# Loads of the expert stage issued inside layer 0, and the last routing done batch by batch

## The chip, the cores and the metric

One core of a Trainium2 chip. Its engines run side by side and meet through semaphores: PE (TensorE, matrix products), DVE (VectorE), ACT (ScalarE), POOL (GpSimd) and SP (SyncE, which here only issues transfers). The metric is the device time of one execution in microseconds (us); lower is better. Float32 throughout, but for a few small bfloat16 tiles.

## What is computed

Two decoder layers on 8 batches of 256 tokens with 256 features. Only layer 0 and its experts matter here:

```python
x = x + linear_attention(layernorm(x))                 # layer 0, per batch
x = x + cross_attention(ctx, layernorm(x), mask)       # layer 0, per batch, ctx is 8 x 256 x 512
xf = layernorm(x).reshape(2048, 256)
logits = xf @ w_router + b_router                      # 8 experts
topv, topi = top_k(softmax(logits), 2)
pos = cumsum(onehot(topi)) - 1                         # place in the expert, in order of tokens
keep = pos < 320                                       # capacity of an expert
buf[topi, pos] = xf                                    # 8 x 320 rows, the "slots"
h = gelu(buf @ w1 + b1)                                # 8 experts, 256 -> 1024
out = h @ w2 + b2                                      # 1024 -> 256
y = weighted sum of the two rows out[topi, pos] of each token
```

Layer 1 is a second attention, a mixing-in of `ctx` ("patches": a root-mean-square norm of `ctx` times `g_init`, and a count of patch ends), and a dense mixture of 8 small experts.

## The kernel before

The kernel has three blocks, one after the other: `layer0`, `experts`, `layer1`. Between two blocks stand a barrier of all engines at the end of the block, a clearing of the block's semaphores on SP and a second barrier (`clear`). Each engine has its own instruction list per block, written by hand in order; nothing is scheduled by a planner.

`layer0` runs over 4 pairs of batches (`PAIRS`), the two batches of a pair interleaved, `h` = 0 and 1 (`b` = (pair, h) in the code). At the end of a pair, DVE adds the cross-attention to `x_all`, makes the norm `N3` and writes the normed rows to `routed[h]`. Routing of a pair (on PE `turn_routed`, `router_logits`, `counts`; on DVE `logits`, `choose`, `slots_taken`, `places`; on ACT `routed_turned`, `top_exps`) is laid between the steps of the next pair, except for the last pair, which has nothing beside it: there the steps stand bare at the end of the block, each step for both batches before the next step. `places` gives `slot[h]`, the row numbers; then POOL's `to_slots` scatters the rows: 4 indirect transfers per batch to the internal DRAM tensor `slots`, counted by the semaphores `sent`. `carry`, the number of places already taken, passes from batch to batch. After the last 8 scatters POOL waits for `sent` of both halves and leaves the block. The first weights of the experts (`w1`) are loaded already during the third pair (`load_w1` on SP).

`experts` runs over 4 pairs of experts. Per pair: PE turns the rows (`rows` into `rowsT`), multiplies by `w1` (8 column tiles, `FT`), ACT applies gelu, PE multiplies by `w2`, DVE adds `b2`. Beside it DVE counts patch ends and scales patches by `g_init`, and ACT squares the patches. PE starts with a wait for `rows_in(b)` of batch 0: the bias `b1` and two transfers of rows. The first loads of the block are: on SP `b1` and rows of experts 0 and 1, then `b2` and `w2` of both; on POOL `lens` and `patch` of batches 0 and 1; on ACT `upto`, `g_init`, `decayT`.

Of the kernel before, what the change touches and what calls it, by code (L numbers as in the profile page):

```python
# [14 lines left out]
F32 = mybir.dt.float32  # L15
BF16 = mybir.dt.bfloat16
I32 = mybir.dt.int32
# [5 lines left out]
P = 128  # L23
NB = 8
S = 256
# [80 lines left out]
def decoder(nc, a):  # L106
    with ExitStack() as ctx:
        def sb(name, shape, dt=F32):
            return ctx.enter_context(nc.sbuf_tensor(name, shape, dt))

        def sem(name):
            return ctx.enter_context(nc.semaphore(name))

        g = {}
        bank = [[ctx.enter_context(nc.psum_tensor(f"bank{h}{k}", [P, 512], F32)) for k in range(4)]
                for h in range(2)]
        g["bank"] = bank

        g["x_all"] = sb("x_all", [P, NB * TB, D])
        g["depool_all"] = sb("depool_all", [P, NB * TB, D])  # L120

        g["choice_w"] = sb("choice_w", [P, NB * TB, 2])
        g["choice_row"] = sb("choice_row", [P, NB * TB, 2], U32)
        g["identf"] = sb("identf", [P, P])
        g["identb"] = sb("identb", [P, P], BF16)
        for name, shape in (("qkv_w", [P, DT, 768]), ("attn_out_w", [P, DT, D]), ("win_w", [P, DT, D]),
                            ("gate_w", [P, DT, NE]), ("rope_cos", [P, TB, 512]), ("rope_sin", [P, TB, 512]),
                            ("b_in", [P, D]), ("gate_b", [P, NE]), ("g_res", [P, DT]),
                            ("expert_b", [P, NE, DT]), ("expert_w", [P, DT, NE * D])):
            g[name] = sb("l1_" + name, shape)  # L130
        g["decayT"], g["place"] = sb("decayT", [P, TB, S]), sb("place", [P, TB])
        g["plug_all"] = sb("plug_all", [P, NB, S], BF16)
        g["s_l1"] = sem("layer1_constants_loaded")

        for name, per, first in (("sent", 64, 64), ("p_in", 32, 0), ("got_in", 64, 0)):
            g[name] = HalfSignal([sem(f"{name}{h}") for h in range(2)], per, first)

        g["slots"] = nc.dram_tensor("slots", (NE * CAP, D), F32, kind="Internal").ap()
        g["expert_rows"] = nc.dram_tensor("expert_rows", (NE * CAP, D), F32, kind="Internal").ap()
        g["w1_in"] = HalfSignal([sem(f"w1_loaded{h}") for h in range(2)], 16)  # L140
        with ExitStack() as early:

            g["w1"] = [early.enter_context(nc.sbuf_tensor(f"w1{h}", [P, DT, F], F32)) for h in range(2)]
# [53 lines left out]

def layer0(nc, a, g, used):
    with ExitStack() as ctx:
# [46 lines left out]
        qv_w = sb("qv_w", [P, DT, 512])  # L246
        k_w = sb("k_w", [P, DT, D])
        lin_out_w = sb("lin_out_w", [P, DT, D])
        src_w = sb("src_w", [P, CT, 512])
        tgt_w = sb("tgt_w", [P, DT, D])  # L250
        out_w = sb("out_w", [P, 2 * DT, D])
        router_w = sb("router_w", [P, DT, NE])
        lin_b = sb("lin_b", [P, D])
        val_b = sb("val_b", [P, D])
        out_b = sb("out_b", [P, D])
# [24 lines left out]
        src = sb2("src", [P, CT, S])  # L280
        mask_row, mask_col = sb2("mask_row", [P, S]), sb2("mask_col", [P, TB])
        mask_bias = sb2("mask_bias", [P, S], BF16)
        xk, xq = sb2("xk", [P, DT, S]), sb2("xq", [P, DT, S])
# [136 lines left out]

        @block.gpsimd
        def _(pool):
# [89 lines left out]
            body(PAIRS - 1, False, True)  # L512
            for h in range(2):
                to_slots((PAIRS - 1, h))
# [88 lines left out]
        def _(pe):  # L603
# [256 lines left out]
            for step in (turn_routed, router_logits, counts):  # L860
                for h in range(2):
                    step((PAIRS - 1, h))

        @block.vector
        def _(dve):
# [248 lines left out]
            for step in (logits, choose, slots_taken, places):  # L1114
                for b in last_pair:
                    step(b)


def experts(nc, a, g, used):

    with ExitStack() as ctx:
# [17 lines left out]
        w1, w2 = g["w1"], sb2("w2", [P, FT, D])  # L1139
        b1, b2 = sb2("b1", [P, FT]), sb2("b2", [P, D])  # L1140
        rows, rowsT = sb2("rows", [P, len(SLOTS), D]), sb2("rowsT", [P, DT, CAP])
# [3 lines left out]
        upto = sb("upto", [P, TB, S])  # L1145
        uptob, ones = sb("uptob", [P, TB, S], BF16), sb("ones", [P, P])
        zero = sb("zero", [P, S])
        g_init, mhalf = sb("g_init", [P, D]), sb("mhalf_m", [P, TB])
        lens = sb2("lens", [P, S], I32)
        patch, square = sb2("patch", [P, TB, DC]), sb2("square", [P, TB, DC])  # L1150
# [5 lines left out]
        s_const, s_set, s_cast = sem("experts_constants_loaded"), sem("m_memsets_done"), sem("m_cast")  # L1156
        rows_in = HalfSignal([sem(f"rows_loaded{h}") for h in range(2)], 48)
        w1_in = g["w1_in"]
        w2_in = HalfSignal([sem(f"w2_loaded{h}") for h in range(2)], 32)
# [15 lines left out]
        def _(sp):  # L1175
            def load_rows(n, h):
                got = rows_in.sems[h]
                sp.dma_start(b1[h][:, :], a["L0_ffn_b1C"][bass.ds(n * P, P), :]).then_inc(got, 16)
                sp.dma_start(rows[h][:, 0:2, :], slots[bass.ds(n * CAP, 2 * P), :].rearrange("(t p) d -> p t d", p=P)).then_inc(got, 16)
                sp.dma_start(rows[h][0:CAP - 2 * P, 2, :], slots[bass.ds(n * CAP + 2 * P, CAP - 2 * P), :]).then_inc(got, 16)  # L1180

            def load_second(n, h):
                got = w2_in.sems[h]
                sp.dma_start(b2[h][:, :], a["L0_ffn_b2"][bass.ds(n * D, D)].partition_broadcast(P)).then_inc(got, 16)
                sp.dma_start(w2[h][:, :, :], a["L0_ffn_w2"][bass.ds(n * F, F), :].rearrange("(c p) d -> p c d", p=P)).then_inc(got, 16)

# [5 lines left out]
            for h in range(2):  # L1192
                sp.sem_inc(out_sent.sems[h], out_sent.first)
                load_rows(h, h)
            for h in range(2):
                load_second(h, h)
            for i in range(0, PAIRS - 1):
                for h in range(2):

                    sp.wait_ge(*h_r((i, h)))  # L1200
                    load_rows(i * 2 + (h + 2), h)
                    load_w1(sp, a, g, i * 2 + (h + 2), h)
                for h in range(2):
# [3 lines left out]
                    load_second(i * 2 + (h + 2), h)  # L1207
# [8 lines left out]
        def _(pool):  # L1216
# [5 lines left out]
            def load(n, h):  # L1222
                pool.dma_start(lens[h][:, :], a["patch_lens"][bass.ds(n * S, S)].partition_broadcast(P)).then_inc(p_in.sems[h], 16)
                pool.dma_start(patch[h][:, :, :], a["ctx"][bass.ds(n * S, S), :].rearrange("(t p) d -> p t d", p=P)).then_inc(p_in.sems[h], 16)

            for h in range(2):
                load(h, h)
# [6 lines left out]
            for i in range(0, PAIRS - 1):  # L1234
# [3 lines left out]
                for b in B:  # L1238
# [4 lines left out]
                    load(i * 2 + (b[1] + 2), b[1])  # L1243
# [4 lines left out]
        def _(act):  # L1248
            KT = "(c p) n -> p c n"
# [946 lines left out]
```

## Time and profile before

| | |
|---|---|
| runs | 1113.8, 1115.0, 1122.1 us, median 1115.0 |
| the profiled execution | 1117.7 us, of them 1115.9 us span (first to last instruction) |
| busy | PE 909.7 us (82%), DVE 757.8 (68%), ACT 465.6 (42%), POOL 196.3 (18%) |
| TensorE clock granted, mean | 0.908 of 2.4 GHz |
| `layer0` | 0 to 403.2 us |
| `experts` | 403.2 to 579.3 us |
| `layer1` | 579.3 to 1115.9 us |

Times in rows are us from the first instruction. In rows of the timeline the first number is the start, the second how long the group took; then the engine, the line, the operation, what it writes and what it reads, and in brackets how long the engine was idle before and which instruction ended that. SPq, ACTq and POOLq are instructions of the sequencers, such as the issue of a transfer. PEld is PE's weight load, which overlaps PE.

### The profile page before, as it was taken

To read this page: it belongs to the slowest core of one execution; us is meant where nothing else is said; L and a number is where in the kernel's file an instruction comes from. 1 tells how busy PE (TensorE), PEld (TensorE's weight loads), DVE (VectorE), ACT (ScalarE), POOL (GpSimd) and SP (SyncE) were. 2 spreads that over 40 slices of the span, in tenths; PEclk is the share of its full clock that TensorE was granted. 3 is DMA by queue.
4 is the path that set the end of the run, shared out by engine and by line. 5 is a ranking of instruction groups with operands and counts; after the bars stand their busy time and mean duration, and the time that the engine had idled before them with its cause. 6 is when DMAs were issued, how large, how long until landed. Compare 5 with 4: busy or idle time off the path is not lost. (4 is left out here: it accounts for less than half of the span.)

```text
span 1115.9 us, 21559 instructions
## 1 busy us (share of the span) xinstructions
PE 909.7 (82%) x8056; PEld 704.8 (63%) x8056; DVE 757.8 (68%) x2889; ACT 465.6 (42%) x1270; POOL 196.3 (18%) x262
## 2 busy tenths in 40 slices
PE   7979989988977519999955786987789786998788
PEld 5857767766754407677643665865567565766567
DVE  3587686688678503423426996789957997679954
ACT  3053243334325113223302663656645664556635
POOL 3202140131131131001012301130020401120020
PEclk9999978999986759999987898998999888997999
DMA  7340010030000055356310100010000100000000
GB/s 275 112 166 20 24 44 20 1 123 21 1 8 7 1 149 167 125 185 216 109 38 24 40 3 1 1 58 2 2 1 20 40 3 1 1 20 2 2 1 19
DMA packets 42312, 57.32 MB, mean 51 GB/s; under 512 B 7202, under 2 KB 35409, under 8 KB 41952
## 3 DMA queue, kind: packets, MB, share of 16 engines
q1 hardware_dynamic: 35584, 40.01, 11.1%
q0 software_dynamic: 5248, 14.69, 4.0%
q10 hardware_dynamic: 1376, 1.25, 0.4%
q8 instruction: 63, 1.03, 0.4%
q14 instruction: 41, 0.34, 0.1%
HBM read 45.97 MB, written 11.53 MB: 52 GB/s over the span
## 5 line engine op out<-in xcount | busy, mean ns | idle before, releaser
L1860 PE MATMUL bank<-xnT_b,l_expert_w 128*128 128x256 f32 x512 | 114.7, 381 | 3.7 <-ACT xnT_b L1596 3.7
L1860 PEld LDWEIGHTS bank<-xnT_b,l_expert_w 128*128 128x128 f32 x512 | 95.8, 190 | 16.9 <-ACT xnT_b L1596 4.7
L1812 PE MATMUL bank<-identf,kept 128*128 128x128 f32 x384 | 69.7, 330 | 30.8 <-DVE kept L1986 30.6
L576 ACT ACTIVATE probs<-bank,nmax 128x256 f32<-128x256 f32 x128 | 59.6, 474 | 80.5 <-DVE nmax L1039 80.5
L1633 ACT ACTIVATE exps<-bank,nmax_b 128x256 f32<-128x256 f32 (+7 forms) x256 | 76.1, 384 | 32.9 <-DVE shared L1973 32.8
L1812 PEld LDWEIGHTS bank<-identf,kept 128*128 128x128 f32 x384 | 53.1, 169 | 45.0 <-DVE kept L1986 44.4
L1302 PE MATMUL bank<-rowsT,w 128*128 128x320 f32 x256 | 75.5, 456 | 0.0
L1986 DVE SCALAR_TENSOR_TENSOR kept<-bank,top,exps 128x256 f32<-128x256 f32 (+7 forms) x256 | 72.9, 348 | 2.8 <-ACT exps L1633 2.8
L1973 DVE MATCH_REPLACE8 shared<-top,bank 128x256 f32<-128x256 f32 (+7 forms) x256 | 73.7, 292 | 0.0
L1266 ACT ACTIVATE hid<-bank,b 128x320 f32<-128x320 f32 x64 | 33.7, 527 | 95.1 <-PE bank L1302 95.1
L1596 ACT ACTIVATE shared<-bank 128x512 f32<-128x512 f32 x96 | 56.4, 597 | 40.4 <-PE bank L1812 39.7
L1302 PEld LDWEIGHTS bank<-rowsT,w 128*128 128x128 f32 x256 | 50.7, 201 | 21.5 <-issue 3.3
L1969 DVE MAX8 top<-bank 128x8 f32<-128x256 f32 (+7 forms) x256 | 57.7, 290 | 1.2 <-issue 1.2
L434 POOL TENSOR_TENSOR rstd<-var,mhalf 128x2 f32<-128x2 f32 x24 | 17.5, 728 | 223.0 <-DVE var L174 220.3
L1979 DVE MAX8 top<-shared 128x8 f32<-128x256 f32 (+7 forms) x256 | 56.3, 284 | 0.0
L1312 PE MATMUL bank<-w,hid 128*128 128x256 f32 x256 | 55.9, 379 | 0.0
L1312 PEld LDWEIGHTS bank<-w,hid 128*128 128x128 f32 x256 | 48.6, 190 | 7.1
L1380 DVE TENSOR_TENSOR outr<-bank,b 128x256 f32<-128x256 f32 x16 | 6.8, 424 | 67.6 <-PE bank L1312 67.6
L793 PE MATMUL bank<-identf,probs 128*128 128x128 f32 x256 | 43.3, 318 | 10.1 <-DVE probs L1048 9.6
L793 PEld LDWEIGHTS bank<-identf,probs 128*128 128x128 f32 x256 | 34.6, 164 | 21.8 <-DVE probs L1048 14.7
L1680 ACT ACTIVATE hid_b<-bank,l_expert_b 128x256 f32<-128x256 f32 x96 | 38.6, 478 | 22.7 <-PE bank L1860 22.6
L1036 DVE TENSOR_REDUCE smax<-bank 128x2 f32<-128x512 f32 x64 | 43.8, 684 | 5.8 <-PE bank L783 5.6
(243 smaller groups left out, 1976.9 us busy)
## 6 DMA issues: line engine op xcount, KB each, us to landing
w<-in_L_ffn_w SPq DMA_DIRECT2D x16, 1024.0 KB, 8.1
src<-in_ctxT SPq DMA_DIRECT2D x8, 512.0 KB, 3.4
patch<-in_ctx POOLq DMA_DIRECT2D x8, 512.0 KB, 5.3
slots<-zeros POOLq DMA_DIRECT2D x8, 320.0 KB, 9.0
l_expert_w<-in_L_ffn_expert_wT SPq DMA_DIRECT2D x1, 2048.0 KB, 10.0
rows<-slots SPq DMA_DIRECT2D x8, 256.0 KB, 5.3
expert_rows<-outr SPq DMA_DIRECT2D x8, 256.0 KB, 2.3
y_dram<-y SPq DMA_DIRECT2D x8, 256.0 KB, 2.2
```

What stands on the lines that cost most here:

```text
L576: act.activation(probs[h][:, j, :], bank[h][j // 2][:, (j % 2) * S:(j % 2 + 1) * S], ACT.Exp, bias=nmax[h][:, ch, j:j + 1], scale=XD ** -0 ...
L793: last = pe.transpose(bank[h][j // 2][:, ((j % 2) * TB + s) * P:((j % 2) * TB + s + 1) * P], probs[h][:, j, s * P:(s + 1) * P], identf[:, :])
L1302: last = pe.matmul(bank[h][j % 4][:, 0:CAP], w1[h][:, c, j * P:(j + 1) * P], rowsT[h][:, c, :], start=(c == 0), stop=(c == DT - 1))
L1312: last = pe.matmul(bank[h][t][0:n, 0:D], hid[h][:, j, s0:s0 + n], w2[h][:, j, :], start=(j == 0), stop=(j == FT - 1))
L1596: act.activation(out, psum, ACT.Copy, **kw).then_inc(done, 1)
L1633: last = act.activation(exps[h][:, o:o + n], bank[h][q][:, o % 512:o % 512 + n], ACT.Exp, bias=nmax[h][:, k:k + 1], scale=RD ** -0.5)
L1812: last = pe.transpose(bank[h][q][:, n * P:(n + 1) * P], kept[h][:, o:o + P], identf[:, :])
L1860: last = pe.matmul(bank[h][e % 3][:, o * S:(o + 1) * S], g["expert_w"][:, k, e * D + o * P:e * D + (o + 1) * P], xnT[h][:, k * S:(k + 1) * ...
L1969: dve.max(top1[h][:, k, :], bank[h][o // 512][:, o % 512:o % 512 + n]).then_inc(top1_r.sems[h], 1)
L1973: dve.match_replace(rest[h][:, o:o + n], top1[h][:, k, :], bank[h][o // 512][:, o % 512:o % 512 + n], -3.0e38).then_inc(rest_r.sems[h], 1)
L1979: dve.max(top2[h][:, k, :], rest[h][:, o:o + n]).then_inc(top2_r.sems[h], 1)
L1986: dve.scalar_tensor_tensor(kept[h][:, to:to + n], bank[h][o // 512][:, o % 512:o % 512 + n], top2[h][:, k, TOPK - 9:TOPK - 8], exps[h][:, ...
```

## The change

The SBUF tensors of the first expert turn are allocated before `layer0`, and `layer0` uses them as its own: `w2` holds the weights of its attention, `b2` and `g_init` its biases, `upto` its `tgt_w`, `patch` its `src`, `rows` its `xk` and `mask_row`. So these tensors are alive in layer 0 until the last pair is through its attention, and then dead.

- SP, at the end of its list in `layer0`, waits for the variance of the last norm `N3` of the last batch (by then all readers are through) and issues 9 loads: `b1` twice, `upto`, `b2` and `w2` of both experts, `g_init`, `decayT`. Then it waits for `sent` of both halves and issues the 4 loads of rows. In `experts` none of these stand any more, and ACT issues no loads there.
- POOL waits for the same variance and issues `lens` and `patch` of both batches ahead of the last 8 scatters.
- The last routing is done batch by batch on PE and DVE. ACT's order is as before.

```diff
@@ decoder
+        g["w2_in"] = HalfSignal([sem(f"w2_loaded{h}") for h in range(2)], 32)
+        g["rows_in"] = HalfSignal([sem(f"rows_loaded{h}") for h in range(2)], 48)
+        g["s_experts"] = sem("experts_constants_loaded")
...
+            g["w1"], g["w2"] = late_sb2("w1", [P, DT, F]), late_sb2("w2", [P, FT, D])
+            g["b1"], g["b2"] = late_sb2("b1", [P, FT]), late_sb2("b2", [P, D])
+            g["rows"], g["lens"], g["patch"] = late_sb2("rows", [P, len(SLOTS), D]), late_sb2("lens", [P, S], I32), late_sb2("patch", [P, TB, DC])
...
+def load_rows(sp, g, n, h):
+    rows, slots, got = g["rows"][h], g["slots"], g["rows_in"].sems[h]
+    sp.dma_start(rows[:, 0:2, :], slots[n * CAP:n * CAP + 2 * P, :].rearrange("(t p) d -> p t d", p=P)).then_inc(got, 16)
+    sp.dma_start(rows[0:CAP - 2 * P, 2, :], slots[n * CAP + 2 * P:(n + 1) * CAP, :]).then_inc(got, 16)
...
+def load_patches(eng, a, g, n, h):
+    got = g["p_in"].sems[h]
+    eng.dma_start(g["lens"][h][:, :], a["patch_lens"][n * S:(n + 1) * S].partition_broadcast(P)).then_inc(got, 16)
+    eng.dma_start(g["patch"][h][:, :, :], a["ctx"][n * S:(n + 1) * S, :].rearrange("(t p) d -> p t d", p=P)).then_inc(got, 16)
@@ layer0
+        w2, rows = g["w2"], g["rows"]
+        qv_w = w2[0][:, 0:4, :].rearrange("p (c a) d -> p c (a d)", a=2)
...
@@ layer0, sync
+            sp.wait_ge(*N3["var"]((PAIRS - 1, 1)))
+            for h in range(2):
+                load_b1(sp, a, g, h, h)
+            sp.dma_start(g["upto"][:, :, :], a["c_upto"].rearrange(KT, p=P)).then_inc(g["s_experts"], 16)
+            for h in range(2):
+                load_second(sp, a, g, h, h)
+            sp.dma_start(g["g_init"][:, :], a["L1_xattn_g_init"][0:D].partition_broadcast(P)).then_inc(g["s_experts"], 16)
+            sp.dma_start(g["decayT"][:, :, :], a["c_decayT"].rearrange(KT, p=P)).then_inc(g["s_experts"], 16)
+            for h in range(2):
+                sp.wait_ge(*sent((PAIRS - 1, h)))
+            for h in range(2):
+                load_rows(sp, g, h, h)
@@ layer0, gpsimd
             body(PAIRS - 1, False, True)
+            pool.wait_ge(*N3["var"]((PAIRS - 1, 1)))
+            for h in range(2):
+                load_patches(pool, a, g, h, h)
             for h in range(2):
                 to_slots((PAIRS - 1, h))
@@ layer0, tensor
-            for step in (turn_routed, router_logits, counts):
-                for h in range(2):
-                    step((PAIRS - 1, h))
+            for h in range(2):
+                turn_routed((PAIRS - 1, h))
+                router_logits((PAIRS - 1, h))
+            for h in range(2):
+                counts((PAIRS - 1, h))
@@ layer0, vector
-            for step in (logits, choose, slots_taken, places):
-                for b in last_pair:
-                    step(b)
+            for b in last_pair:
+                logits(b)
+                choose(b)
+                slots_taken(b)
+                places(b)
@@ experts, sync
-                load_rows(h, h)
-            for h in range(2):
-                load_second(h, h)
@@ experts, gpsimd
-            for h in range(2):
-                load(h, h)
@@ experts, scalar
-            act.dma_start(upto[:, :, :], a["c_upto"].rearrange(KT, p=P)).then_inc(s_const, 16)
-            act.dma_start(g_init[:, :], a["L1_xattn_g_init"][0:D].partition_broadcast(P)).then_inc(s_const, 16)
-            act.dma_start(decayT[:, :, :], a["c_decayT"].rearrange(KT, p=P)).then_inc(s_const, 16)
```

DVE's list at the end of `layer0`, before the change: the steps go through both batches in turn (the digit at a name is the batch).

```order
L874 TENSOR_TENSOR logit0<-bank00,router_b 128x16
L874 TENSOR_TENSOR logit1<-bank10,router_b 128x16
L882 MAX top0<-logit0 128x8 x2
...
L895 TENSOR_TENSOR ohb0<-oneh0 128x16
L882 MAX top1<-logit1 128x8 x2
...
L895 TENSOR_TENSOR ohb1<-oneh1 128x16
L901 TENSOR_TENSOR taken0<-bank00,carry 128x16
...
L924 CAST slot0<-slotf0 128x4
```

The same place with the change:

```order
L924 TENSOR_TENSOR logit0<-bank00,router_b 128x16
L932 MAX top0<-logit0 128x8 x2
...
L945 TENSOR_TENSOR ohb0<-oneh0 128x16
L951 TENSOR_TENSOR taken0<-bank00,carry 128x16
...
L974 CAST slot0<-slotf0 128x4
...
L989 TENSOR_TENSOR choice_w<-wk0,ws0 128x4
L924 TENSOR_TENSOR logit1<-bank10,router_b 128x16
```

`slot0` now stands ahead of all work for batch 1. On PE the logits of batch 0 moved ahead of the turning of batch 1.

SP's list with the change, from the last load of `w1` to the end of the block (before, L199, the end of the block, followed directly on L195):

```order
56 L209 DMA b10<-in_L0_ffn_b1C 128x8
...
60 L221 DMA w20<-in_L0_ffn_w2 128x8x256
61 L220 DMA b21<-in_L0_ffn_b2 128x256
62 L221 DMA w21<-in_L0_ffn_w2 128x8x256
63 L459 DMA g_init<-in_L1_xattn_g_init 128x256
64 L460 DMA decayT<-in_c_decayT 128x2x256
65 L214 DMA rows0<-slots 128x2x256
66 L215 DMA rows0<-slots 64x256
67 L214 DMA rows1<-slots 128x2x256
68 L215 DMA rows1<-slots 64x256
69 L231 UNCONDITIONAL_BRANCH
```

The loads of rows moved ahead of the end of the block, which is the branch in the last row.

## Rows read from the trace of the kernel before

**Rows 1.** List of waits, 360 to 450 us: us in total, times, longest.
```profile
PE bank L1277 <- DMA rows<-slots: 29.7, 2, 28.2
```
**Rows 2.** Timeline of the first expert turn: the loads of rows and PE.
```profile
403.66 0.48 SPq L1179 DMA_DIRECT2D rows<-slots  x1
...
413.17 1.90 PE L1277 MATMUL bank<-identf,rows 128*128 128x128 f32 x6 [28.24 <-DMA rows<-slots]
...
416.52 1.90 PE L1277 MATMUL bank<-identf,rows 128*128 128x128 f32 x6 [1.45 <-DMA rows<-slots]
...
418.35 12.50 PE L1302 MATMUL bank<-rowsT,w 128*128 128x320 f32 x40
```
**Rows 3.** Timeline of POOL: first scatter, start of batch 1, last scatter, next block.
```profile
387.67 1.05 POOL L456 DMA_INDIRECT slots<-routed,slot  x1 [0.53 <-issue]
...
392.55 0.21 POOL L453 TENSOR_TENSOR idle_a<-mhalf 128x1 f32<-128x1 f32 x1
...
396.76 0.97 POOL L456 DMA_INDIRECT slots<-routed,slot  x1 [0.30 <-issue]
403.20 0.10 POOL L1217 MEMSET mhalf_m<- 128x2 f32 x1 [5.47 <-POOLq L161]
```
**Rows 4.** End of the layer 0 block, POOL's sequencer: duration in ns, start.
```profile
L199 POOLq COMPARE_BRANCH  x1: 41/41/41, 399.0 to 399.0; - x1
L199 POOLq DRAIN  x1: 3337/3337/3337, 399.1 to 399.1; - x1
```
**Rows 5.** Timeline of the last routing, PE and DVE.
```profile
378.85 2.11 PE L628 MATMUL bank<-router_w,updT 128*128 128x8 f32 x16
...
379.84 0.17 DVE L874 TENSOR_TENSOR logit<-bank,router_b 128x16 f32<-128x16 f32 x1 [1.54 <-PE bank L628]
...
381.00 0.17 DVE L874 TENSOR_TENSOR logit<-bank,router_b 128x16 f32<-128x16 f32 x1 [0.98 <-PE bank L628]
...
382.70 0.18 DVE L895 TENSOR_TENSOR ohb<-oneh 128x16 bf16<-128x16 f32 x1
...
384.40 0.17 DVE L895 TENSOR_TENSOR ohb<-oneh 128x16 bf16<-128x16 f32 x1
...
385.04 0.17 DVE L901 TENSOR_TENSOR taken<-bank,carry 128x16 f32<-128x16 f32 x1 [0.18 <-PE bank L616]
...
385.44 0.26 DVE L911 TENSOR_TENSOR posm<-oneh,taken 128x16 f32<-128x16 f32 x2
...
386.69 0.17 DVE L924 CAST slot<-slotf 128x4 uint32<-128x4 f32 x1
...
387.88 0.16 DVE L939 TENSOR_TENSOR choice_w<-wk,ws 128x4 f32<-128x4 f32 x1
```
**Rows 6.** All loads of rows from `slots`, all turns: us from issue to landing.
```profile
DMA to landing us min/median/max: 3.3/5.4/9.0
```
**Rows 7.** Transfers from 403.2 to 421.6 us: amount and rate.
```profile
DMA packets 4381, 4.96 MB, mean 269 GB/s; under 512 B 522, under 2 KB 4059, under 8 KB 4379
```
**Rows 8.** Table by stretch: busy us of each engine, then granted clock (0.50 is half), DMA.
```profile
419.00:420.00 1.00, 1.00 (x3) 0.67 (x2) 0.96 (x3) 0.00 (x0) 0.00 (x0) 0.50 1.10 350
421.20:421.40 0.20, 0.20 (x2) 0.20 (x1) 0.20 (x2) 0.20 (x1) 0.00 (x0) 0.61 0.71 246
```
**Rows 9.** Timeline: issues of transfers on POOL and SP, and POOL's last power ahead.
```profile
376.77 0.69 POOL L434 TENSOR_TENSOR rstd<-var,mhalf 128x2 f32<-128x2 f32 x1 [2.73 <-remote]
...
404.44 0.77 POOL L1224 DMA_DIRECT2D patch<-in_ctx  x1
...
15.22 4.99 SPq L380 DMA_DIRECT2D mask_row<-in_mask  x1
```
**Rows 10.** Timeline of ACT at the head of the experts.
```profile
413.29 0.63 ACT L1261 ACTIVATE square<-patch 128x512 f32<-128x512 f32 x1 [1.00 <-DMA patch<-in_ctx]
...
416.97 1.28 ACT L1266 ACT_TABLE_LOAD   x1
...
420.89 0.53 ACT L1266 ACTIVATE hid<-bank,b 128x320 f32<-128x320 f32 x1 [2.64 <-PE bank L1302]
```

More of the change, by code:

```diff
@@ L140, in decoder, with late_sb2 @@
         g["w1_in"] = HalfSignal([sem(f"w1_loaded{h}") for h in range(2)], 16)
+        g["w2_in"] = HalfSignal([sem(f"w2_loaded{h}") for h in range(2)], 32)
+        g["rows_in"] = HalfSignal([sem(f"rows_loaded{h}") for h in range(2)], 48)
+        g["s_experts"] = sem("experts_constants_loaded")
         with ExitStack() as early:
-            g["w1"] = [early.enter_context(nc.sbuf_tensor(f"w1{h}", [P, DT, F], F32)) for h in range(2)]
+            def late_sb2(name, shape, dt=F32):
+                return [early.enter_context(nc.sbuf_tensor(f"{name}{h}", shape, dt)) for h in range(2)]
+            g["w1"], g["w2"] = late_sb2("w1", [P, DT, F]), late_sb2("w2", [P, FT, D])
+            g["b1"], g["b2"] = late_sb2("b1", [P, FT]), late_sb2("b2", [P, D])
+            g["rows"], g["lens"], g["patch"] = late_sb2("rows", [P, len(SLOTS), D]), late_sb2("lens", [P, S], I32), late_sb2("patch", [P, TB, DC])
+            g["upto"] = early.enter_context(nc.sbuf_tensor("upto", [P, TB, S], F32))
+            g["g_init"] = early.enter_context(nc.sbuf_tensor("g_init", [P, D], F32))
             for part in (layer0, experts):
@@ L279, in layer0 @@
         qT, ctxT, kvo = sb2("qT", [P, DT * S]), sb2("ctxT", [P, DT, D]), sb2("kvo", [P, DT, D])
-        src = sb2("src", [P, CT, S])
-        mask_row, mask_col = sb2("mask_row", [P, S]), sb2("mask_col", [P, TB])
+        src = [x[:, :, :].rearrange("p t (a s) -> p (t a) s", s=S) for x in g["patch"]]
+        mask_row, mask_col = [x[:, 2, :] for x in rows], sb2("mask_col", [P, TB])
         mask_bias = sb2("mask_bias", [P, S], BF16)
-        xk, xq = sb2("xk", [P, DT, S]), sb2("xq", [P, DT, S])
+        xk, xq = [x[:, 0:DT, :] for x in rows], sb2("xq", [P, DT, S])
         vb = sb2("vb", [P, TB, D])
@@ L1138, in experts @@
         bank, identf = g["bank"], g["identf"]
-        w1, w2 = g["w1"], sb2("w2", [P, FT, D])
-        b1, b2 = sb2("b1", [P, FT]), sb2("b2", [P, D])
-        rows, rowsT = sb2("rows", [P, len(SLOTS), D]), sb2("rowsT", [P, DT, CAP])
+        w1, w2, b1, b2 = g["w1"], g["w2"], g["b1"], g["b2"]
+        rows, rowsT = g["rows"], sb2("rowsT", [P, DT, CAP])
         hid, outr = sb2("hid", [P, FT, CAP]), sb2("outr", [P, len(SLOTS), D])
         decayT, place, plug_all = g["decayT"], g["place"], g["plug_all"]
-        upto = sb("upto", [P, TB, S])
+        upto, g_init, lens, patch = g["upto"], g["g_init"], g["lens"], g["patch"]
         uptob, ones = sb("uptob", [P, TB, S], BF16), sb("ones", [P, P])
         zero = sb("zero", [P, S])
-        g_init, mhalf = sb("g_init", [P, D]), sb("mhalf_m", [P, TB])
-        lens = sb2("lens", [P, S], I32)
-        patch, square = sb2("patch", [P, TB, DC]), sb2("square", [P, TB, DC])
+        mhalf, square = sb("mhalf_m", [P, TB]), sb2("square", [P, TB, DC])
         lensf, ends, wrap = sb2("lensf", [P, S]), sb2("ends", [P, S]), sb2("wrap", [P, S])
@@ L1154, in experts @@
         ssum, msq, rrms = sb2("ssum", [P, TB]), sb2("msq", [P, TB]), sb2("rrms", [P, TB])
[L1156 to L1159, printed above, removed]
+        s_const, s_set, s_cast = g["s_experts"], sem("m_memsets_done"), sem("m_cast")
+        rows_in, w1_in, w2_in = g["rows_in"], g["w1_in"], g["w2_in"]
         p_in = g["p_in"]
@@ L1175, in _ @@
         def _(sp):
[L1176 to L1185, printed above, removed]
             def store(n, h):
@@ L1242, in _ @@
                     pool.wait_ge(*sq_r(b))
-                    load(i * 2 + (b[1] + 2), b[1])
+                    load_patches(pool, a, g, i * 2 + (b[1] + 2), b[1])
             for h in range(2):
```

28 lines of the change are left out of this document (14 added, 14 removed).

## The prediction, made before the changed kernel was run

> **What bounds the kernel now.** I read the page's slices of the span first. PE is busy in all of them but at the seam between the layer 0 block and the experts, where it is nearly idle while hardly a byte is moved. So the list of waits for 360 to 450 us came next: PE waits 29.7 us in two pieces for rows, 28.2 of them in one [rows 1]. Then I read the seam in the timeline as a chain, from behind. PE starts the experts at 413.17, because the rows of expert 0 landed then; they were issued at 403.66, as the block had begun at 403.20 [rows 2, 3]. The block began there because POOL left layer 0 last: its last scatter was issued by 396.76 + 0.97 = 397.73, its wait for `sent` was over at 399.0, and then a drain of 3.34 us ran to 402.4 [rows 3, 4]. POOL's eight scatters stand at 1.3 us each with nothing between them, so the first one, at 387.67, sets them all; it waited for `slot0`, written by DVE at 386.69 to 386.86 [rows 3, 5]. Ahead of that DVE runs the routing steps of both batches in turn.
>
> The chain is thus: DVE's routing up to `slot0`; 8 scatters; landing (1.3); POOL's drain (3.3) and the two barriers (0.8); loads of rows (9.97 from block start to PE); PE.
>
> **Routing by batch.** PE had the sums for the logits of both batches in one run of 16 products, 2.11 us [rows 5]. With the change batch 0's half (about 1.05) runs while DVE still norms batch 1, so DVE can do `logit0` at 379.84 as now or a hair earlier (its list ahead of it is the same). What goes is the wait for `logit1` at 381.00: `choose` of batch 0 can follow at once. Before, from `logit1` to the start of `ohb0` it took 382.70 - 381.00 = 1.70; from the start of `ohb1` to `taken1`, with PE's counts between, 385.04 - 384.40 = 0.64; from `taken` to `posm` 0.40; from `posm` to the end of `slot0` 386.86 - 385.44 = 1.42 [rows 5]. In the new order: 379.84 + 1.70 + 0.64 + 0.40 + 1.42 = 384.00, against 386.86. I take 384.1, since `ohb0` must now pass through PE bare; gain 2.7.
>
> This gain holds for the last scatter only if batch 1 is ready when POOL has issued four. POOL would come to batch 1 at 392.55 - 2.7 = 389.8 [rows 3]. DVE: `places` of batch 0 starts at 382.6 and lasts 388.04 - 385.44 = 2.6; then `logit1` at 385.2, and the same 4.16 us chain ends at 389.4 to 389.6 [rows 5]. That is 0.2 to 0.4 ahead of POOL. So the scatters should stay unbroken, with little to spare: each us that DVE is later costs one. The last scatter is then issued by 395.0, `sent` is full at 396.3, and the block ends at 400.5.
>
> **Rows behind the scatters.** SP sees `sent` at 396.3, with POOL's drain of 3.34 us still to run [rows 4]. SP's four issues (about 0.5 each when queues are short, [rows 2]) are over by 398.4, ahead of the drain, so they do not delay the barrier. The shortest landing of such a load is 3.3 us [rows 6]; the second load of expert 0, issued 0.5 later, lands at about 400.1 to 400.3, just ahead of the block's start. PE begins at 400.7. Beside the 2.7 of the routing this is 413.17 - 403.20 = 9.97 less about 0.2: gain 9.8. Expert 1's rows land by 401.5, when PE is still turning expert 0 (1.9 us), so PE's second wait of 1.45 goes too [rows 2]. Sum so far 2.7 + 9.8 + 1.45 = 13.9, rounded down from 13.95.
>
> **The early loads.** They are hidden by the routing and the scatters. From the diff: `w2` 2 x 1 MB, patches 2 x 0.5, `lens` and `b2` 4 x 0.125, `upto` and `decayT` 2 x 0.25, `g_init` 0.125, 4.3 MB in decimal terms. At the 269 GB/s of the burst they make today [rows 7] that is 16 us, and at the 350 of its full stretches [rows 8] 12. They start behind the last variance, 376.8 [rows 9], with the first bytes perhaps 1 us later (my estimate), and end between 390 and 394, ahead of 396.3. So the rows should find free queues. If not, a load of rows takes up to 9.0 as now [rows 6], and the gain shrinks by at most 9.0 - 3.3 = 5.7. POOL issues its four loads from 377.5 to about 380.5 (0.77 for the longest today, [rows 9]), ahead of `slot0` at 384.1, so 3.6 us of slack. The first scatters then share the engines with the burst, but only the last one's landing counts, and at 395.0 the burst is over.
>
> At 436 GB/s plus 2.0 us per transfer, which the Trainium skill gives (DMA: Bandwidth & Descriptors, Anatomy of one DMA), the 4.3 MB would take about 12 us as well and the sum would stay as it is. The rows above show a lower rate, 269 GB/s, in the burst of 403 to 421 us, and I keep theirs.
>
> **ACT and DVE behind PE.** ACT now starts at 400.6 with `uptob` (a pass over as many elements as a square, 0.63) and the four squares, which with their waits took 416.97 - 413.29 = 3.7, then the table load of 1.28 [rows 10]: ready for gelu at 406.2. PE reaches the products with `w1` at 400.7 + 3.8 = 404.5; the first gelu came 2.5 us after that point before [rows 2, 10], that is 407.0 now, so ACT is in time by 0.8 us. DVE's counts of patch ends start when it has copied the rows of expert 1, which moves with PE.
>
> **The clock.** Before, the granted clock stood at half (1.2 GHz) until 421.3, 2.95 us into the `w1` products that began at 418.35 [rows 2, 8]; PE had been broken off for 1.45 us at 415. It came up 4.8 us after the work became unbroken, at 416.52. If it comes up as long after 400.7, that is 405.5, only 1.0 us into these products. Saved: (2.95 - 1.0) / 2 = 1.0 us. The bounds are 0 (it comes up as far into the products as before) and 1.5 (all of them at full clock); I take 0.7.
>
> **Sum.** 13.9 + 0.7 = 14.6. The later turns wait for nothing that this moves, and layer 1 has the same instructions. The profiled execution took 1117.7 us (1115.9 of span), so it would be 1103.1; against the median of 1115.0 it is 1100.4. The profiled one is 2.7 above the median, and as I can't tell which is nearer to what a new series gives, I say 1101.
>
> **Rivals.**
>
> *A part of the gain is lost at one of the two tight places.* Either batch 1's `slot` comes late: if DVE's small operations are each held up, its chain of 4.2 us a second time costs up to 2 us. Or the burst is still running when rows are issued: up to 5.7. For it speaks that both margins (0.3 and 2.4 us) are smaller than the durations they hang on; against it that both chains are read from the same operations. Gain 9 to 12.5: 1102.5 to 1106.
>
> *No change that can be measured.* This needs the start of the expert products to hang on something else than rows. ACT is nearest, ready at 406.2, and even so it would leave 12 of the gain; so only the full 5.7 and the full 2.7 lost together give 6: 1109.
>
> *Slower: POOL is held at its issues.* POOL now issues 12 transfers in a row from 377.5, and the scatters stand behind the patches in its list. SP's longest issue, with queues full, took 4.99 us [rows 9]. If each of the 12 took T, the last scatter would be issued at 377.5 + 12 T. The gain of rows and second wait, 11.2 us, is used up when this is 397.7 + 11.2 = 408.9, so at T = 2.6 us; at 4.99 the last scatter is issued at 437.4, 39.7 late, and the time is 1115 + 39.7 - 11.2 = 1143. Against it: a patch issued in the burst at 404 took POOL 0.77, and its eight scatters 0.97 to 1.05 beside DVE's routing [rows 3, 9].
>
> The Trainium skill has a rule by which this would happen (SBUF — State Buffer, section "SBUF: two separate sides" and the one on the bandwidth-pool intuition behind it): a transfer issued from GpSimd has its descriptors written by GpSimd, and a float32 copy on VectorE from SBUF to SBUF locks it out, 620 ns becoming 3100. Issues of that length would, by the formula above, give 1115 + 377.5 + 37.2 - 408.9 = 1121 and make it slower. The trace disagrees so far, with 1.05 us for the scatter beside DVE's smallest operations; the new issues at 377.5 to 380.5 stand beside the last two of DVE's larger norm operations, and after these DVE computes nothing until 379.84.
>
> **How the numbers follow.** The forecast (gain 13 to 16.5) 0.62; a part lost (9 to 13) 0.23, of which two fifths are still above 1%; no measurable change 0.08; slower 0.03; more than 16.5, with the clock up early in other turns too, 0.04. One per cent is 11.2 us, about what a measurement of this kernel can tell from no change. Faster: 0.62 + 0.09 + 0.04 = 0.75; slower 0.03; the rest, 0.22, within 1%. The range leaves out the slower case and the ends: 1097 (gain 18 against the median, or 16.5 against a low series) to 1109 (gain 6 against the median, or 8.7 against the profiled execution).
>
> **What would show it.** Right: first scatter near 385.0 and no gap before the fifth; block start near 400.5; PE's turning of rows at 400.7 and unbroken for 3.8 us; first `w1` product near 404.5; the second turn 14 to 15 us earlier than now; no difference in layer 1. Wrong: a gap on POOL ahead of batch 1 (routing term), an idle PE behind the block's start with rows as the cause (rows term), issues on POOL of over 1 us (slower case), the clock not up by 405.5 (clock term), or a block that starts well behind POOL's drain because SP came last.

## The result and the profile after

The changed kernel took 1105.6 us (median; 1096.9 to 1108.3), the kernel before 1114.6 (1113.8 to 1122.1), a ratio of 0.9883 with the interval 0.9845 to 0.9921. So it is faster; by how much is less certain, as the two medians lie 9.0 us apart and the ratio stands for 13 us or 1.2%. Measured again in six runs it was 1102.9 against 1118.2, 15.3 us apart, ratio 0.9861 (0.9821 to 0.9900). The profiled execution took 1105.1 us, of them 1103.3 span, against 1115.9 before: 12.6 less.

The head of the page of the changed kernel: PE's hole in the 14th and 15th slice is still there, but its emptier one has 4 tenths of work where it had 1, and the transfers have moved ahead into it.

```profile
PE   7989988988977649999937778978789786998788
...
DMA  7340010030000244654320000010000100000000
```

The timeline of the changed kernel's seam, DVE, POOL and SP from the last variance of layer 0 to the block start, is what answers to [rows 3, 5] and the SP row of [rows 2]:

```profile
377.50 0.17 DVE L184 TENSOR_SCALAR var<-mv 128x2 f32<-128x2 f32 x1
...
380.76 0.17 DVE L924 TENSOR_TENSOR logit<-bank,router_b 128x16 f32<-128x16 f32 x1 [1.48 <-remote]
...
384.83 0.17 DVE L974 CAST slot<-slotf 128x4 uint32<-128x4 f32 x1
...
385.83 1.07 POOL L501 DMA_INDIRECT slots<-routed,slot  x1 [0.55 <-issue]
...
390.21 0.17 DVE L974 CAST slot<-slotf 128x4 uint32<-128x4 f32 x1
...
390.77 0.22 POOL L498 TENSOR_TENSOR idle_a<-mhalf 128x1 f32<-128x1 f32 x1
...
395.01 0.97 POOL L501 DMA_INDIRECT slots<-routed,slot  x1 [0.30 <-issue]
397.20 0.38 SPq L214 DMA_DIRECT2D rows<-slots  x1
...
401.79 0.10 POOL L1251 MEMSET mhalf_m<- 128x2 f32 x1 [5.80 <-POOLq L171]
...
401.82 3.71 PE L1301 MATMUL bank<-identf,rows 128*128 128x128 f32 x12 [13.37 <-PEq L171]
...
405.46 3.03 PE L1326 MATMUL bank<-rowsT,w 128*128 128x320 f32 x5
```

Read from the last variance, which in this execution stood at 377.50 and in the one before at 376.52 (0.98 us of difference that arose in layer 0, see below). `slot` of batch 0 is 7.33 + 0.17 us behind it, where it was 10.17 + 0.17. The eight scatters have no gap ahead of the fifth: batch 1's `slot` was ready at 390.38, POOL came to it at 390.77. SP's loads of rows start at 397.20, 4.6 us ahead of the block start. PE turns both experts' rows without a break from 401.82 on, released by the barrier (L171) and no longer by a load, and reaches the first `w1` product at 405.46.

I call the stretch from the last variance of layer 0 to the first `w1` product the seam: 418.35 - 376.52 = 41.8 us before, 405.46 - 377.50 = 28.0 after, 13.9 less. The rest of the 12.6: +1.0 by layer 0, +0.1 in the experts behind the first product, +0.2 in layer 1 (536.6 before, 536.8 after).

None of these three is shown to be an effect of the change; they are smaller than what one execution differs from the next. In the experts it is the clock that differs. Each expert turn takes 38.6 us or 40.2 to 40.3, as the granted clock stays up or falls at its head, as these rows of the turning of rows at the head of turns 2 to 4 show, of the changed kernel's profile (behind the slower one, 2.54 us, the granted clock was 0.75 from 483 to 485):

```profile
443.51 2.33 PE L1301 MATMUL bank<-identf,rows 128*128 128x128 f32 x12 [1.01 <-DVE outr L1409]
482.13 2.54 PE L1301 MATMUL bank<-identf,rows 128*128 128x128 f32 x12 [1.01 <-DVE outr L1409]
522.34 2.34 PE L1301 MATMUL bank<-identf,rows 128*128 128x128 f32 x12 [1.00 <-DVE outr L1409]
```

The distances are 38.62 and 40.21; in the profile taken when the changed kernel was run again, 38.63 and 38.62, and that execution's span was 1095.6. The last variance of layer 0 stood anywhere from 373.4 to 382.7 in the profiles of this study, with the same instructions ahead of it. Single executions lay up to 10 us below and 7 us above the median of their series, so what 2 us do must be read in the seam.

### The profile page after: what moved, and what is told of

Read it like the earlier page. It is cut to its first block and busy times, and to the rows that moved or that the text cites. A ratio compares the mean times of both kernels' runs of the same rounds, so it can differ in the third digit from the quotient of the medians.

```text
span 1103.3 us, 21559 instructions
## 1 busy us (share of the span) xinstructions
PE 912.7 (83%) x8056; PEld 707.8 (64%) x8056; DVE 758.4 (69%) x2889; ACT 465.4 (42%) x1270; POOL 196.3 (18%) x262
## 5 line engine op out<-in xcount | busy, mean ns | idle before, releaser
L1836 PEld LDWEIGHTS bank<-identf,kept 128*128 128x128 f32 x384 | 54.1, 171 | 43.3 <-DVE kept L2010 42.7
L1620 ACT ACTIVATE shared<-bank 128x512 f32<-128x512 f32 x96 | 56.4, 597 | 39.3 <-PE bank L1836 38.7
L1704 ACT ACTIVATE hid_b<-bank,l_expert_b 128x256 f32<-128x256 f32 x96 | 38.6, 478 | 22.7 <-PE bank L1884 22.6
L1571 POOL TENSOR_TENSOR rstd_b<-var_b,mhalf_b 128x2 f32<-128x2 f32 x24 | 20.0, 832 | 155.1 <-DVE var_b L184 142.3
```

The costliest lines, as they stand in the source:

```text
L1620: act.activation(out, psum, ACT.Copy, **kw).then_inc(done, 1)
L1836: last = pe.transpose(bank[h][q][:, n * P:(n + 1) * P], kept[h][:, o:o + P], identf[:, :])
```

## The experiments

The table has, for each kernel profiled, the seam, the first turn (first `w1` product to the head of turn 2), the sum of both, and the ratio to the kernel before with its interval.

| kernel | seam | first turn | sum | ratio |
|---|---|---|---|---|
| before | 41.8 | 37.8 | 79.7 | 1 |
| changed | 28.0 | 38.1 | 66.0 | 0.9883 (0.9845 to 0.9921) |
| e0 changed, again | 28.1 | 37.9 | 66.0 | 0.9861 (0.9821 to 0.9900) |
| e1 rows at block start | 31.0 | 38.1 | 69.1 | 0.9877 (0.9831 to 0.9922) |
| e2 routing by step | 30.7 | 38.3 | 69.0 | 0.9923 (0.9890 to 0.9955) |
| e3 only the routing | 39.3 | 39.1 | 78.3 | 0.9994 (0.9969 to 1.0019) |
| e4 only rows early | 27.9 | 45.3 | 73.2 | 0.9937 (0.9908 to 0.9967) |
| e5 patches at block start | 27.9 | 37.9 | 65.8 | 0.9905 (0.9866 to 0.9944) |
| e6 no wait of POOL | 26.6 | 38.6 | 65.2 | 0.9874 (0.9840 to 0.9908) |
| e7 short seam | 26.2 | 38.9 | 65.1 | 0.9866 (0.9829 to 0.9903) |
| e8 `w2` at block start | 28.0 | 38.0 | 66.0 | 0.9890 (0.9843 to 0.9937) |
| e9 constants at block start | 28.0 | 37.9 | 65.9 | 0.9878 (0.9834 to 0.9921) |
| e10 shared tensors only | 43.3 | 38.9 | 82.2 | 0.9993 (0.9967 to 1.0020) |
| e11 short seam, `w2` late | 25.7 | 39.1 | 64.7 | 0.9858 (0.9832 to 0.9884) |

**e0, the changed kernel again.**

> The changed kernel itself, to size it against the one before on one chip. My account (theory A: the seam alone gives the gain): from the last variance of layer 0 to the first w1 product 28.0 us, against 41.8 before, so 13.9 less, and nothing elsewhere but the scatter of the TensorE clock from run to run, some us either way; median 12 to 14 us below before. Rival B: layer 0 itself has become slower by about 1 us through the new tensors (the profiled run reached its last norm 1.0 us later): then the last variance stands 1 us late again, at 377.5 and not 376.5, and the median gain is 1 us less than the seam's.

Measured: seam 28.1, and the median 15.3 us below before. The last variance stood at 373.4 this time, not 377.5, so that position tells nothing against layer 0's tensors.

**e10, the tensors alone.** All loads and the routing as before, layer 0 in the shared tensors.

```diff
-        qv_w = sb("qv_w", [P, DT, 512])
+        qv_w = w2[0][:, 0:4, :].rearrange("p (c a) d -> p c (a d)", a=2)
```

> The kernel before with the changed kernel's tensors alone: layer 0 works in the shared tensors, all loads and the routing order are as before. Theory A: no difference to the kernel before, seam 41.8 us, ratio 1.000 within its interval. Rival B (layer 0 is slower in the shared tensors): 1 us or more slower, ratio 1.001 or above, and the run of the changed kernel gives back that much of its seam.

Measured 0.9993 (0.9967 to 1.0020): no loss is seen, though one of 1 us (0.1%) can't be excluded. The seam missed my figure, 43.3 and not 41.8, and the reason is the clock. The timeline of this run and the stretches around it:

```profile
380.49 3.42 PE L661 MATMUL bank<-router_w,updT 128*128 128x8 f32 x16
```
```profile
378.00:380.00 2.00, 0.42 (x2) 0.42 (x3) 0.73 (x2) 0.00 (x0) 0.68 (x1) 0.61 0.00 0
380.00:382.00 2.00, 2.00 (x12) 2.00 (x11) 0.00 (x0) 0.60 (x1) 0.00 (x0) 0.50 0.03 8
```

The 16 small products took 3.42 us at half clock (0.50) where they took 2.11 [rows 5] (there the clock was 1.00 from 378 to 380), and step by step DVE waits for the last of them. `slot` of batch 0 ended 12.1 us behind the last variance, not 10.3; 0.4 of these 1.7 came back at PE's second wait, which was 1.0 and not 1.45. By batch, the slow products of batch 1 are hidden: in the changed kernel they took 1.87 us for 8 while DVE worked on batch 0.

**e2 and e3, the routing undone, and the routing alone.**

```diff
-            for b in last_pair:
-                logits(b)
-                choose(b)
-                slots_taken(b)
-                places(b)
+            for step in (logits, choose, slots_taken, places):
+                for b in last_pair:
+                    step(b)
```

> The changed kernel with the last routing step by step for both batches, as before. Theory A: slot of batch 0 comes 2.8 us later, the eight scatters, the drain and PE with it; 2.7 us slower than the changed kernel, seam 30.7 us. Rival: the routing order is worth nothing, as the scatters now wait behind the patches in POOL's queue and land late anyway; then the seam stays within 0.5 of 28.0 us.

> The kernel before with the routing by batch alone. Theory A: slot of batch 0 2.8 us earlier, all behind it with it: 2.7 us faster than before, seam 39.1 us instead of 41.8. Rival (the terms are not additive: the loads at the head of the experts set PE's start, not the block start): no change, 41.8.

Seams 30.7 and 39.3: 2.7 more than the changed kernel, 2.6 less than the kernel before. So the term is 2.6 to 2.7 from either side, and it adds to the rest. In time, e2 is 0.6% slower than e0, with intervals that overlap by 0.1%, and e3's 0.9994 shows none of it: its first turn was 1.2 us longer as the clock came up later, and of the remaining 1.3 us (0.12%) a ratio of this width can show nothing.

In e3 DVE was late for the fifth scatter, as my small margin had it possible:

```profile
386.35 0.27 DVE L926 CAST slot<-slotf 128x4 uint32<-128x4 f32 x1
...
387.40 0.99 POOL L456 DMA_INDIRECT slots<-routed,slot  x1 [0.51 <-issue]
```

The gap is 0.51 and not 0.16, and the whole costs 0.4 us. The same gap stands in e4 and e5. In these three, where POOL issues no patches ahead of the scatters, `slot` of batch 1 ended 13.15 us behind the last variance, and 12.87 in e0; DVE's four `oneh` operations of batch 1 took 0.87 us in e3 and 0.63 in e0. Why is not shown.

**e1, rows at the block start.**

```diff
 layer0, sync
-            for h in range(2):
-                sp.wait_ge(*sent((PAIRS - 1, h)))
-            for h in range(2):
-                load_rows(sp, g, h, h)
 experts, sync
                 sp.sem_inc(out_sent.sems[h], out_sent.first)
+                load_rows(sp, g, h, h)
```

> The changed kernel with the four loads of rows back at the head of the experts; w2, patches and constants stay early. Theory A: the queues are free then, a load lands 2.5 to 3.0 us after its issue instead of 9, so PE starts 3.3 us after the block start (0.03 with the change, 9.97 before) and the kernel is about 3.3 us slower than the changed one, 9 to 10 faster than before: two thirds of the rows term come from the free queues, one third from loading behind the scatters. Rival: the rows from the slots land slowly whatever else is moved (first reads behind the scatters' writes), PE starts 6 us or more after the block and most of the gain is gone.

Seam 31.0, 3.0 more. The timeline of this run: block start at 401.56, rows issued from 401.64, PE at 404.64.

```profile
401.64 0.38 SPq L214 DMA_DIRECT2D rows<-slots  x1
...
404.64 3.73 PE L1298 MATMUL bank<-identf,rows 128*128 128x128 f32 x12 [16.41 <-DMA rows<-slots]
```

With empty queues rows take 3 us from the block start to PE, with all loads at once 10 [rows 2, 3]. So of the 9.9 us which the rows term brought, 6.9 come from what no longer stands beside the rows in the queues, and 3.0 from issuing them behind the scatters. In time the 3 us can't be told from the changed kernel (0.9877 against 0.9883 and 0.9861).

**e4, e5, e8, e9: which of the other loads must be early.** In e4 all but `b1` and rows are back at the block start; in e5 only `lens` and the patches, in e8 only `b2` and `w2`, in e9 only the constants (`upto`, `g_init`, `decayT`). The edit of e8:

```diff
 layer0, sync
-            for h in range(2):
-                load_second(sp, a, g, h, h)
 experts, sync
+            for h in range(2):
+                load_second(sp, a, g, h, h)
```

> The changed kernel, but only b1 and the rows are loaded in layer 0; w2, b2, patches, lens and the three constants are loaded at the head of the experts as before (same tensors, same order of queues). Theory A1 (PE's rows are all that matters up to the first product): PE starts at the block start as in the changed kernel and the seam stays 28.0 us; but ACT takes patches and constants ahead of its first gelu, and these land 8 to 12 us behind the block start, so PE stalls at the fifth column tile: first turn 3 to 6 us longer, kernel 3 to 6 us slower than the changed one. Rival A2: ACT catches up unseen, no more than 1 us slower than the changed kernel.

> The changed kernel with lens and patch back on POOL's list at the head of the experts; all else early. Theory A: with an empty queue the scatters of the last pair land in 2.1 us instead of the median of 4.9, but the last one does not count on it, and the drain is 3.3 instead of 3.7: block start 0.3 earlier, seam 27.6. Patches then land 5 us behind the block start, ACT's squares end 3 us later and the gelu starts late by about 3 us, of which the four banks of slack hide most: first turn 0 to 2 us longer. Rival: the patches ahead of the scatters cost more than they bring, as the seam's first part gets 1 us or more shorter without them.

> The changed kernel with b2 and w2 back at the head of the experts on SP; rows, patches, constants early. The run with only the rows early was 7.2 us longer in its first turn, as the constants for ACT landed 12.6 us after their issue in the common burst. If w2 itself is not needed before 30 us into the turn (theory A), seam and first turn are those of the changed kernel: 28.0 and 37.8 to 38.1 us. Rival: w2 late matters of itself, PE waits for it at the second product, first turn 39 us or more.

> The changed kernel with upto, g_init and decayT back at the head of the experts on ACT; rows, w2, patches early. With empty queues they land some 4 us behind the block start, ACT's squares and table load end near 9.5 us instead of 5.4, the first gelu comes 3 us later than now: theory A: four banks of slack hide it in part, first turn 0 to 2 us longer than 38; so the 7.2 us of the run with only the rows early are the burst's, not the constants' own. Rival: the constants alone cost 5 us or more.

Each of the three groups moved back by itself costs nothing in these stretches: seams 27.9 to 28.0, first turns 37.9 to 38.0; in time, 0.9878 to 0.9905, none can be told from the changed kernel. (In e5 I had expected a seam of 27.6, from the shorter drain of 3.34 us. The drain came so, but what it gave was lost again at the late fifth scatter.) All together they cost 7.2 us in the first turn (I had expected 3 to 6), with the seam unchanged, and in time the interval of e4 (0.9908 to 0.9967) lies above that of e0 (0.9821 to 0.9900). The waits of e4 from 400 to 450 us:

```profile
ACT uptob L1278 <- DMA decayT<-in_c_decayT: 27.6, 1, 27.6
...
PE bank L1326 <- ACT hid L1290: 4.4, 1, 4.4
```

The transfer list of e4 for 400 to 426 us, and that of e9 for 396 to 412, have the same load, KB and time to landing at the end:

```profile
decayT<-in_c_decayT ACTq DMA_DIRECT2D x1, 256.0 KB, 12.6
```
```profile
decayT<-in_c_decayT ACTq DMA_DIRECT2D x1, 256.0 KB, 3.5
```

ACT needs the constants ahead of its first work, and they took 12.6 us in the common burst and 3.5 alone. ACT's first gelu then started at 418.80 in e4, 14.3 us behind PE's first `w1` product (404.49), and PE ran out of its four banks. That wait is 4.4 of the 7.2 us. The rest is the clock: it fell while PE stood still and was at half again for the products that followed, up to 424.8, as these stretches of e4 show (the last column but two is the granted clock). Half of 5.4 us is 2.7, which my 3 to 6 had left out.

```profile
418.00:420.00 2.00, 0.62 (x1) 0.50 (x2) 1.86 (x6) 1.99 (x4) 0.00 (x0) 0.50 0.00 1
424.00:426.00 2.00, 2.00 (x10) 1.51 (x8) 1.52 (x4) 0.54 (x2) 0.00 (x0) 0.81 0.00 0
```

With one group alone at the block start the first gelu was late too, 5.2 us behind the first `w1` product in e9 and 7.0 in e5 against 2.5 in the changed kernel, but PE's banks hid that. What the early loads buy together is thus that not all of them stand in the queues at once when ACT wants patches and constants.

**e6, e7, e11: where the end of the seam hangs now.**

```diff
 e6, layer0, gpsimd
-            for h in range(2):
-                pool.wait_ge(*sent((PAIRS - 1, h)))
 e7, besides: layer0, vector
-                finish(dve, dve_own)
+                if not last_turn:
+                    finish(dve, dve_own)
 e7, besides: layer0, tensor
             for h in range(2):
                 turn_routed((PAIRS - 1, h))
+                if h:
+                    counts((PAIRS - 1, 0))
                 router_logits((PAIRS - 1, h))
-            for h in range(2):
-                counts((PAIRS - 1, h))
+            counts((PAIRS - 1, 1))
```

> The changed kernel without POOL's wait for the scatters at the end of layer 0, which SP does in any case before it loads the rows. If POOL's drain of 3.3 to 3.7 us is a fixed cost that starts when POOL leaves (theory A), it starts 1.2 us earlier, at the last scatter's issue, and the block and PE start 1.0 to 1.3 us earlier, as SP's loads of rows then end nearly with the drain: seam about 26.9 us. Rival: the drain waits for the scatters' own completion and ends when it did, so nothing changes (within 0.3 us in the seam).

> The kernel without POOL's wait, with two more edits: DVE leaves out the clearing of its 11 own semaphores in the last pair (the block's end clears them all), and PE takes the counts of batch 0 ahead of the logits of batch 1. If the chain through slot of batch 0 sets all that follows (theory A), logits of batch 0 come 1.0 us earlier and everything with them: seam 25.5 us against 28.0 of the changed kernel and 26.6 without POOL's wait alone. Rival: PE's logits of batch 0 or POOL's loads of patches are then in the way and the seam stays at 26.6.

> The kernel with the short seam (no wait of POOL, no clearing of DVE's own semaphores in the last pair, counts of batch 0 ahead of logits of batch 1), and b2 and w2 loaded at the head of the experts. In the run with the short seam SP saw the scatters landed 1.95 us behind the last one's issue, against 1.22 in the changed kernel, while decayT still landed at 396.9: if the burst of early loads is what held the scatters (theory A), 2.4 MB less in it bring 1.2 back, the block starts 4.5 us behind the last scatter and the seam is 25.5 us, the first turn 38 to 39. Rival: SP's own issues of rows set the end whatever the burst, seam 26.2 as before. The whole kernel 15 to 17 us below the kernel before.

POOL's drain at the end of layer 0, durations in ns and start, in the changed kernel and in e6:

```profile
L231 POOLq DRAIN  x1: 3664/3664/3664, 397.4 to 397.4; - x1
```
```profile
L231 POOLq DRAIN  x1: 6925/6925/6925, 392.2 to 392.2; - x1
```

In e6 the sequencer reached the drain while scatters were still being issued, so the row is longer, but it ended at 399.1, 3.7 us behind the last scatter's issue (395.4), where with the wait it ended 5.1 us behind it. The drain does not wait for the landing in addition: the seam is 1.4 us shorter, 26.6.

e7 brought `slot` of batch 0 1.1 us forward (6.2 us behind the last variance, not 7.3), but the seam went only to 26.2. SP's row shows where the rest stayed; the last scatter was issued by 395.53 and SP got on at 397.48, 1.95 us later, against 1.22 in the changed kernel:

```profile
394.56 0.97 POOL L501 DMA_INDIRECT slots<-routed,slot  x1 [0.31 <-issue]
...
397.48 0.38 SPq L214 DMA_DIRECT2D rows<-slots  x1
```

The burst of early loads was still running (`decayT`, issued at 389.85, took a further 7.0 us). e11 takes the 2.4 MB of `w2` and `b2` out of it, and SP again gets on 1.22 us behind the last scatter's issue (393.79 to 395.01):

```profile
392.82 0.97 POOL L499 DMA_INDIRECT slots<-routed,slot  x1 [0.30 <-issue]
395.01 0.38 SPq L214 DMA_DIRECT2D rows<-slots  x1
```

Seam 25.7, the shortest; I had said 25.5. So the burst did hold the scatters in e7. The rival had a part in it all the same. In e7 the drain was over at 399.3, but the block started at 400.73, 1.15 us behind the end of SP's last issue of rows (399.58), and in e11 it is 1.14 us again (397.27 and 398.41). With POOL's wait gone and `slot` earlier, SP with its four issues is thus the last engine to reach the end of the block, and the burst decides when it may begin them. In time none of the three can be told from the changed kernel: 0.9874, 0.9866 and 0.9858 against 0.9883 and 0.9861, each within the intervals of the others in the table above. Half of the shorter seam is given back in the first turn, which is 0.7 to 1.2 us longer than in e0, since the clock came up later in the `w1` products:

| | PE's start | clock up | behind the first `w1` product | first turn |
|---|---|---|---|---|
| e0 | 397.8 | 404.6 | 3.1 | 37.9 |
| changed | 401.8 | 408.9 | 3.4 | 38.1 |
| e6 | 399.9 | 408.1 | 4.5 | 38.6 |
| e7 | 400.8 | 409.6 | 5.2 | 38.9 |
| e11 | 398.5 | 407.5 | 5.4 | 39.1 |

I have not tried why it comes up later in these; that stays open.

## Why the prediction was right, and where it was off

It said 1101 us (1097 to 1109), faster by more than 1% at 0.75. The median was 1105.6, and 1102.9 when run again. More than 1% is borne out by the second series (0.9821 to 0.9900) and not by the first alone, whose interval ends at 0.9921. The account of the seam held: a sum of 13.9 without the clock, and 13.9 measured, though not each term to the digit: the block start gave 2.4 and not 2.7, rows and second wait together 11.5 and not 11.25. By steps:

- **Routing, 2.7.** Measured at `slot`: 2.8; by e2 and e3 2.7 and 2.6. The margin for batch 1, said to be 0.2 to 0.4, was 0.39.
- **Rows, 9.8, and the second wait, 1.45.** From block start to PE 0.03 us instead of 9.97, and 3.64 from there to the first `w1` product instead of 5.18: 9.9 and 1.5. Rows landed in 2.5 to 3.0 us rather than the 3.3 that I took as the shortest. The Trainium skill (DMA: Bandwidth & Descriptors, Anatomy of one DMA) gives 2.0 us plus bytes over 436 GB/s for a transfer issued by GpSimd, an estimate of 2.6 for 256 KB. SP issues these, and the trace has 2.8 for them in the median (2.6 in e11), close to it.
- **Block start.** 2.7 us earlier in the forecast, 2.4 measured (counted from the last variance: 403.20 - 376.52 = 26.68 before, 401.79 - 377.50 = 24.29 after). POOL's drain had been taken as a constant of 3.34 and took 3.66. In e3, e4, e5 and e10, where POOL issues no patches ahead of the scatters, it took 3.34 again, and 3.66 in every run that has them and POOL's wait, so the 0.3 goes with these issues of POOL. Leaving them out does not shorten the seam, as the fifth scatter then comes late (e3).
- **Early loads hidden.** Right in effect, with less to spare than I said. I had the burst end between 390 and 394. Its last load, `decayT`, was issued only at 388.61, as SP was held 5.1 us at the load before, and landed 7.8 us later, at 396.4 (395.4 counted as before, from a last variance at 376.52):

```profile
383.08 5.11 SPq L459 DMA_DIRECT2D g_init<-in_L_xattn_g_init  x1
...
388.61 0.40 SPq L460 DMA_DIRECT2D decayT<-in_c_decayT  x1
```

  That is 0.8 us ahead of the loads of rows. The step that was off is the length of the burst, bytes over a rate and 1 us ahead of it. It is not the held SP that made it late, as the transfers went on at 322 GB/s in the mean from 383 to 388, while it was held. The start was slow: loads were issued from 377.7 on, but until 382 little moved. These are the amounts of 377 to 382 and of 382 to 395:

```profile
DMA packets 334, 0.25 MB, mean 49 GB/s; under 512 B 279, under 2 KB 279, under 8 KB 333
```
```profile
DMA packets 3629, 4.24 MB, mean 326 GB/s; under 512 B 348, under 2 KB 3323, under 8 KB 3627
```

  The 326 GB/s lie between the two rates that I had used. What they leave out is, by my estimate from these rows, 2.5 us at the start, and the 1.4 us from 395 to 396.4 in which the last load landed. Why the start is so slow is not shown. e7 shows what lies behind the margin.
- **The clock, 0.7.** This step failed. It was to come up 4.8 us after PE's start, at 405.5, as PE was not broken off any more. It came up at 408.9, 7.1 us after the start and 3.4 us into the `w1` products, where it was 3.0 before. These stretches of the changed kernel answer to [rows 8]:

```profile
408.40:408.80 0.40, 0.40 (x2) 0.22 (x1) 0.40 (x2) 0.12 (x1) 0.00 (x0) 0.50 0.00 0
408.80:409.20 0.40, 0.40 (x3) 0.30 (x2) 0.37 (x2) 0.00 (x0) 0.00 (x0) 0.85 0.00 0
```

  The term was -0.2 and not 0.7, just below the lower bound of 0 that I gave. One earlier stretch was not enough to say when it rises: over the runs here it came 6.8 to 11.2 us after PE's start. With it the second turn began 12.7 us earlier (443.51 against 456.18; 13.7 counted from the last variance) and not 14 to 15.
- **ACT in time.** Its first gelu stood at 408.00, 2.5 us behind the first `w1` product as before [rows 2, 10]; the table load ended at 406.2.
- **The slower rival.** POOL was not held. These are its issues of patches:

```profile
379.08 0.77 POOL L227 DMA_DIRECT2D patch<-in_ctx  x1
...
380.41 0.71 POOL L227 DMA_DIRECT2D patch<-in_ctx  x1
```

  The first of these and the load of `lens` ahead of it stood beside a norm operation of DVE's (378.55 to 379.29). The lock-out that the Trainium skill describes (SBUF — State Buffer, section "SBUF: two separate sides") did not show: no issue was longer than 0.77, and the scatters took 0.97 to 1.07. That page speaks of a copy; in the changed kernel no copy of DVE's from SBUF to SBUF stood beside an issue of patches, so the rule itself is not tested.

Of the 4.6 us between 1101 and 1105.6 the clock term is 0.9. The rest can't be assigned: I worked from a median of three runs plus a sum read from one execution, and a single execution can lie further off than that. So the closeness of 1101 to the two medians is in part luck, and what bears out the forecast is the seam: 41.8 us before, and 28.0 and 28.1 in two executions after.

## What to carry to other kernels

When two blocks meet and the second begins with a burst of loads, find the one load that the first instruction needs: its time can be mostly that of the others in the queues (6.9 of 9.9 us here, shown with all the others moved away). The loads left over can then stand at the block start in part: here any one group of three could, and all three together cost 7.2 us. A block's end has costs of its own, such as a drain of POOL, under which a dependent load can be issued by another engine that waits for the same semaphore. When many loads are moved forward, don't count only their bytes over a rate: leave time for a slow start of the burst (here 0.25 MB in the first 4.3 us) and for the landing of the last load. And where a stall is priced, add what the clock costs behind it (2.7 us behind 4.4 in e4).

## What was not expected of the hardware

- POOL's drain at a block end: 3.34 us when the block's last transfers were scatters alone, 3.66 with four loads ahead of them; started early it still ended 3.7 us behind the last scatter's issue.
- The eight last scatters landed in a median of 4.9 us beside the burst (2.1 without), and it cost nothing until the last of them was touched (e7).
- SP was held for 5.1 us at the issue of a 128 KB load behind two of 1 MB (7.0 in e0; 2.4 in e5, where POOL's patches don't stand beside them), while the transfers went on at 322 GB/s.
- The burst of early loads moved 0.25 MB in its first 4.3 us, and 326 GB/s in the 13 us behind them.
- The routing step by step is exposed to the clock: 16 small products took 2.11 or 3.42 us, as it stood.
